# Sending the maxima of an attention step from ScalarE's queue, in three transfers, and computing layer 0's maxima further ahead

### Which function is being tuned?

```python
h = layernorm(x) * (1 + ca) + sa
# layer 0: rms-normed q and k, a causal window of 64 keys.  layer 1: rotated q and k, causal over all keys
scores = einsum('bhqd,bhkd->bhqk', q, k) * 16 ** -0.5
scores = where(allowed, scores, -inf)
out = einsum('bhqk,bhkd->bhqd', softmax(scores), v)
x = x + ga * (out @ wo + bias)
x = x + gb * moe(layernorm(x) * (1 + cb) + sb)     # 8 experts, 2 per token
```

### What does the change do?

`send_max` issues three transfers for a step in place of six: each part's two destination rows, 64 partitions apart, go in one transfer from 32 partitions of `nmp`. A step's transfers therefore raise `max_in` by 48 and not by 96. SP issues none of them any more. ScalarE issues them within `act_step`, directly behind the exponential number `send_at`: u = 9 in layer 0 (the second one of st 4) and u = 31 in layer 1 (the second one of st 15). In layer 0 the copy of `act_sums` for the first half stands behind the same exponential, and now behind the sending. ScalarE first waits there for `nmp_ready`.

In layer 0 `M0` is 5 and not 2. Three units (5 to 7) are left for the step, `nmT` stands behind st 3, and five units (0 to 4) of the second next step follow it, behind st 3 to st 7. Three more units are made ahead of the first step. Layer 1's plan is as before.

ScalarE's loop covers batches 1 and 2; batch 3 is written out behind it, since the last step sends nothing.

```diff
-            M0 = NM * 3 // 10
+            M0 = NM * 3 // 10 if layer else 5
...
                 eng.wait_ge(nmp_ready, s + 1)
                 for c in range(3):
-                    for r in range(2):
-                        eng.dma_start(Qs[par][ROW2 * r + KROWS + c:ROW2 * r + KROWS + c + 1, :, :].rearrange("a p (i q) -> a (p i) q", q=P),
-                                      nmp[2 * TPB * r:2 * TPB * (r + 1), c, :]).then_inc(max_in[par], 16)
+                    eng.dma_start(Qs[par][KROWS + c:KROWS + c + ROW2 + 1:ROW2, :, :].rearrange("r p (i q) -> r (p i) q", q=P), nmp[:, c, :]).then_inc(max_in[par], 16)
...
+            send_at = 2 * sum(1 for item in plan[:plan.index(("nmT",))] if item[0] == "st") + (3 if layer else 1)
+
-            def act_step(act, hg, s):
+            def act_step(act, hg, s, last=False):
...
+                    if u == send_at and not (last and hg == SETS - 1):
+                        send_max(act, (hg + 1) % SETS, s + 1)
...
-                        if not last or hg < SETS - 1:
-                            send_max(sp, (hg + 1) % SETS, s + 1)
...
-                            pe.wait_ge(max_in[hg], 96 * b + 96)
+                            pe.wait_ge(max_in[hg], 48 * b + 48)
...
-                    with act.Fori(1, B) as b:
+                    with act.Fori(1, B - 1) as b:
                         for hg in range(SETS):
                             act_step(act, hg, SETS * b + hg)
+                    for hg in range(SETS):
+                        act_step(act, hg, SETS * (B - 1) + hg, True)
```

### What did one profiled run look like?

The page is one execution under the profiler, slowest core; times in us unless marked ns, Lnnn a source line. Parts: engine busy times, 40 slices in busy tenths (PEclk is TensorE's granted clock), DMA queues, the critical chain, the costliest instruction groups (busy, mean ns, idle before and its releaser), DMA issues. The chain is left out here.

```text
span 2597.5 us, 54227 instructions
## 1 busy us (share of the span) xinstructions
PE 1835.0 (71%) x17852; PEld 1308.4 (50%) x17853; DVE 1558.0 (60%) x2850; ACT 1102.0 (42%) x2152; POOL 516.7 (20%) x462
## 2 busy tenths in 40 slices
PE   5993767775577999999119779989886240399940
PEld 2772444454466999998115333433335230277740
DVE  3653554447445666666449589889865874155556
ACT  2651443344354444444015347767783532133310
POOL 0441000001480000000546600000000236300036
PEclk8996888785567999999659879999998555699975
DMA  4333333202372111111523422222201016222244
GB/s 131 113 117 120 123 110 103 76 16 82 128 239 85 48 48 46 47 48 41 158 84 130 157 81 80 82 85 69 73 10 43 23 44 208 97 83 81 83 156 149
DMA packets 197091, 240.13 MB, mean 92 GB/s; under 512 B 27764, under 2 KB 156436, under 8 KB 196420
## 3 DMA queue, kind: packets, MB, share of 16 engines
q1 hardware_dynamic: 178852, 183.93, 22.4%
q0 software_dynamic: 17696, 54.02, 6.1%
q10 hardware_dynamic: 384, 0.05, 0.0%
HBM read 133.10 MB, written 103.84 MB: 91 GB/s over the span
## 5 line engine op out<-in xcount | busy, mean ns | idle before, releaser
L829 DVE TENSOR_REDUCE a_mx<-a_pmx 128x4 f32<-128x512 f32 (+1 forms) x448 | 458.2, 1057 | 174.7 <-PE a_pmx L780 149.2
L877 ACT ACTIVATE a_probs<-a_pst 128x512 f32<-128x512 f32 (+2 forms) x832 | 421.6, 561 | 292.3 <-PE a_pst L796 256.0
L1799 PE MATMUL m_ph<-m_zh,m_w 128*128 128x256 f16 x2808 | 322.7, 274 | 18.5 <-DVE m_zh L1877 18.3
L1813 PE MATMUL m_py<-m_w,m_zh 128*128 x2808 | 319.3, 273 | 0.1
L1799 PEld LDWEIGHTS m_ph<-m_zh,m_w 128*128 x2808 | 272.9, 98 | 59.9 <-issue 25.8
L1813 PEld LDWEIGHTS m_py<-m_w,m_zh 128*128 128x128 f16 x2808 | 268.3, 98 | 35.4 <-issue 2.0
L1936 POOL DMA_INDIRECT m_got<-m_ys_d,m_slot x128 | 126.1, 985 | 769.9 <-issue 769.3
L809 PE MATMUL a_pacc<-a_probs,a_V 128*32 128x256 f32 (+4 forms) x3456 | 254.6, 378 | 0.7 <-ACT a_probs L877 0.3
L790 PE MATMUL a_pst<-a_Qs,a_Ks 51*128 51x192 f16 (+4 forms) x1280 | 164.2, 314 | 102.3 <-DMA a_Qs<-a_nmp 70.3
L1883 DVE CAST m_zh<-x_res 128x512 f16<-128x512 f32 x234 | 99.5, 425 | 207.4 <-ACT x_res L1849 103.9
L1847 ACT ACTIVATE x_res<-m_ph,m_b,m_s 128x256 f32<-128x256 f32 x312 | 157.2, 561 | 126.3 <-PE m_ph L1799 117.1
(11 more groups left out here) (207 smaller groups left out, 2991.0 us busy)
## 6 DMA issues: line engine op xcount, KB each, us to landing
xs_d<-a_zero POOLq DMA_DIRECT2D x26, 768.0 KB, 4.9
m_zh<-xs_d SPq DMA_DIRECT2D x78, 256.0 KB, 2.7
m_ys_d<-x_res SPq DMA_DIRECT2D x78, 256.0 KB, 2.1
v_d<-p_vt SPq DMA_DIRECT2D x16, 1024.0 KB, 4.6
parts_d<-p_part SPq DMA_DIRECT2D x64, 256.0 KB, 2.6
a_V<-v_d SPq DMA_DIRECT2D x32, 512.0 KB, 3.9
a_Qs<-parts_d SPq DMA_DIRECT2D x192, 64.0 KB, 2.7
a_Ks<-parts_d SPq DMA_DIRECT2D x192, 64.0 KB, 2.4
```

The costliest lines, as they stand in the source:

```text
L829: nc.vector.tensor_reduce(mx[:, part, :, ps[0]:ps[0] + len(ps), i], src, AX.X, ALU.max).then_inc(m_done, 1)
L877: nc.scalar.activation(probs[:, (hg * NV + g) % NGB, 2 * a + u % 2, 0:w], pst[:, bank(hg, u), 0:w], ACT.Exp, scale=HD ** -0.5).then_inc(ex ...
L1799: mm = nc.tensor.matmul(ph[:, (G * par + g) % 4, q * ROWS:(q + 1) * ROWS], self.w1[:, bass.ds(e, 1), c, wp, m * P:(m + 1) * P].rearrange(" ...
L1813: mm = nc.tensor.matmul(py[:, a, 0:D], hh[:, par, m, hp, a * P:(a + 1) * P], self.w2[:, bass.ds(e, 1), m, wp, :].rearrange("p a n -> p (a ...
```

### What were the times without the change?

| | |
|---|---|
| median of 3 runs | 2609.05 us (2609.0 to 2611.69) |
| time of the profiled execution | 2599.41 us |
| its span, first to last instruction | 2597.5 us |
| mean granted TensorE clock | 0.827 |
| busy share of the span: PE, DVE, ACT | 71%, 60%, 42% |
| attention of layer 0 | from about 205 us to 547 us of the span |
| attention of layer 1 | from about 1483 us to 1956 us of the span |

### What was predicted before the run?

Layer 0 was taken as bound by TensorE's scores waiting for the maxima's transfers, layer 1 by VectorE. Layer 0 -59.4 and layer 1 +10 (15 - 2.7 - 2.3) gave -49.4 us: 2609 to 2560, range 2540 to 2590.

### What happened to the run time?

Change in run time: -3.4%.

The changed kernel takes 2519.86 us (median of 4 runs, 2518.75 to 2525.14) against 2610.37 for the kernel before in the same comparison (2609.0 to 2613.14): a ratio of 0.9656, with a 95% interval of 0.9639 to 0.9673, or 90.5 us less. The forecast was 49 us less, with a range that ended at 2540. The direction was right and the size was not. The profiled execution took 2518.75 us, with a span of 2516.7.

A forecast was written before the change was run, and what follows sets the result against it.

The forecast's parts named there:

- 15 x 1.0 = +15 us: Layer 1: ScalarE's issues behind exponential 31 make the next pair 1.0 us late each step, +15 us (12 to 25).
- The copy is 1.65 to 2.0 us later; I take 1.8: Layer 0: three ScalarE issues ahead of the first half's copy delay it and TensorE's transposes, 1.8 us a step.
- 13.10 us for a step without the wait: Layer 0: length of a step at full clock without the scores' wait for the maxima; 14.9 us with the copy's delay.
- The clock: Layer 0: TensorE falls to 1.2 GHz behind the new wait in a quarter to a fifth of steps, 4 us (0 to 21).
- Case A: Rival: TensorE's clock falls in every layer 0 step behind the new wait, 17 us more, 2577 us; chance 0.13.
- The turn of TensorE's loop: Layer 0, boundary into batch 2: a 4.62 us idle, hidden under the wait before, will show; gain 0 there.
- the start: Start of layer 1: first scores wait for three transfers instead of six, -2.3 us (0 to -2.3).
- ScalarE's turn: Layer 1, ScalarE's loop turn into batch 3: written out, its idling goes, -2.7 us (0 to -2.7).
- B: Rival: ScalarE's issues are cheaper, fully overlapped, and the clock does not fall; -58.5 us, 2551 us; chance 0.14.
- C: Rival: merged two-row transfers land late, at 3.7 us; layer 0 hides it, layer 1 loses 12 us, 2572; chance 0.09.
- D: Rival: ScalarE's issue is dear, slower than before above 1.2 us an issue; 2648 us at 1.645; chance 0.03.
- E: Rival: the wait returns at layer 0's boundary as ScalarE sends late; only layer 1's +10 stays, 2619 us; chance 0.01.

### Why was the prediction wrong?

*The step that failed* is the overlap of ScalarE's issues with its exponentials. The prediction let the issues begin at the end of the second exponential of the pair ahead of them, or 0.35 to 0.45 us before it; they begin with the first one of the pair. This made "15 x 1.0 = +15 us" in layer 1 come to 0, the largest single miss, and it cost the copy's delay in layer 0 part of its size. Layer 1's steps kept their length, which the prediction had named as a sign that it is wrong.

*The mechanism of layer 0 was right.* The wait at the boundary went, the transfers' landing is hidden, and the transposes' wait for the copy took the place, as in the steps forecast. Four sizes were off, which account for all of the 18.8 us between 232.1 us forecast for the 15 periods and the 213.3 measured:

- *"The copy is 1.65 to 2.0 us later; I take 1.8"* allowed 0.35 us of overlap, with the exponential still running. The issues start before u = 9 does, so that 0.75 of the 1.61 us lie beside the exponentials (u = 9 ends at 332.87), and an issue costs 0.53 us, not 0.635. The transposes are 1.16 us later, and a step is 1.0 us longer than with the sending behind the copy. The lower bound was too high as well.
- *13.10 us for a step without the wait* was 0.38 too much: with nothing in the way it takes 12.72 us. In the kernel with the sending behind the copy, st 0 begins at 253.03, st 2 at 256.54 and the next st 0 at 265.75: items 0 and 1 take 3.51 us where 3.70 was put, and the rest 9.21 where 9.40 was read. With the first point: 14.9 forecast, 13.76 measured as the mean of 12 steps (all but the first and the two at the loop's turn, the short last one among them), 13.7 us in all.
- *The clock*: 4 us were set aside, and it did not fall in any of those steps. Case A was judged by an idle time of 2.2 us, which did not come about: 1.52 did. The kernel with four issues shows that at 2.1 to 2.3 us it falls in about half the steps, so the doubt was right for that length. That it never fell at 1.52 was in part luck of this execution: the same layer 0 lost 2.6 us to it in the kernel with the sending inside a pair.
- *The turn of TensorE's loop* gained 2.3 us where 0 was forecast, since 1.3 us of the stall showed before already (the gap between the exponentials of the two steps was 6.40 us there, about 5.1 at most other boundaries); low clock behind it took 1.2 back in the next step.

*In layer 1 the term "+1.0 us, 15 times" was wrong outright*: it was 0. The chain from a late pair to VectorE exists, as the kernels with four issues and with the sending inside a pair show (+0.65 and +0.32 us a step); but the issues were placed behind the second exponential's end, when they begin with the first one's start. Counted from there, 1.6 us end before the next pair's 1.75. This is 15 of the 40 us by which the time was missed; layer 0's sizes are 18.8. The bound from below, 12 us, excluded the truth because it allowed no more overlap than 0.45 us.

*The other terms of layer 1*: the start gave 2.3 as forecast; ScalarE's turn 4.1 and not 2.7, since the step behind it also ran 3.4 us at half clock before; the two steps at TensorE's turn came out 2.5 us shorter, which the kernel before shows too in its second profile; 0.9 is mostly the short waits of the earlier trace rows, which had been put at nothing; and the last step of layer 0 is 1.4 us shorter by the clock.

*The rivals.* B named the right thing, cheaper and overlapped issues, but stopped at "fully overlapped" meaning one exponential: 2551. C did not come: in the kernel with the old place the third merged issue begins at about 272.88 and the scores that wait for it start 1.75 us later, the landing of the earlier trace rows. By the Trainium skill's rule that was weighed for it ("DMA: Bandwidth & Descriptors", Why a DMA increments its semaphore by 16 and not by 1) these transfers run on two engines; that they land later for it, no run here shows at this size. D is real as a mechanism: with six issues in place of three the move is slower than the kernel before; with four it is not, so it turns at an issue time per step between 2.4 and 3.7 us. E did not come.

### What carries over to other kernels?

Cost a DMA issue on a compute engine from the moment that its queue gets past the instructions already handed over, not from the end of the last of them, and ask which single instruction stands behind it for which another engine waits: moving the sending behind that one copy was worth 15 us, and SP's queue did as well. When a stall is removed or made, look at the clock too: a delay of 2 us cost nearly twice its length once TensorE fell to 1.2 GHz behind it. And before transfers are moved ahead of others on one queue, check that the ones behind don't come due earlier by the same change.

### What did the runs show of the hardware?

- ScalarE's queue begins to issue while the exponential before the last is still running: 332.12 against 332.00 in layer 0, 1492.01 against 1492.00 in layer 1, with one more exponential handed over each time. Placed between the two of a pair, it began with the exponential directly ahead of it (1499.52 for both).
- A transfer with two destination rows was cheaper to issue than one with one row: 0.53 us against 0.62 on ScalarE (three in 1.60, six in 3.73).
- In layer 0 TensorE's clock stayed up behind idle times of 1.4 to 1.7 us in all 12 ordinary steps of the changed kernel, but fell behind two such waits (1.54 and 1.52 us) in another kernel with the same layer 0. It fell in 6 of 11 steps behind 2.14 to 2.32 us, and in all 15 steps of the kernel with six, behind 3.4 us and more.
- The turn of TensorE's loop cost 3 to 5 us with no releaser in the trace, and not the same in two executions of one kernel; written out, it cost nothing.
